# Attention with learned position bias: the low part of q and k formed in PSUM, and ScalarE's unit reordered

## What was changed

Low part: before, ScalarE copied the projection from PSUM twice, as `raw` (fp32) and as `hi` (fp32r), and VectorE wrote `lo = raw - hi`. Now TensorE adds a matmul with a scaled negative identity times `hi` to the projection in its bank, and ScalarE copies what is left as `lo`. `raw` is kept for q only. The masks of the low bits are made in place in `T3`, so that ScalarE's integer copy waits for the moves of the unit before. For tiles 0 and 1 of a unit VectorE takes the maximum over all 840 far columns in one reduce, and waits for ScalarE's copy of the tile first. ScalarE's order in a slot is new.

```diff
     def place_parts(sp, n, pp, i):
-        sp.wait_ge(lo_set, 4 * n + LOWS[i] + 1)
+        sp.wait_ge(proj_set, PJ * n + i + 1)
...
+    def pe_remainder(pe, n, i):
+        what, half = USES[i]
+        pe.wait_ge(hi_set, 4 * n + SPLITS[i] + 1)
+        pe.matmul(m.pM[:, :], m.minus["qk".index(what)][:, :], m.hi[half][:, :], start=False, stop=True,
+                  skip_group_check=True).then_inc(lo_mm, 1)
...
     def act_bytes(act, g):
         act.wait_ge(T_ready, g + 1)
-        ge(act, bits_ready, 2 * g)
+        ge(act, moved, 6 * g)
...
     def act_project(act, n, pp, i):
-            act.activation(m.raw[half][:, :], m.pM[:, :], ACT.Copy, scale=scale)
-            last = act.activation(m.hi[half][:, :], m.pM[:, :], ACT.Copy, scale=scale)
+            if what == "q":
+                act.activation(m.raw[half][:, :], m.pM[:, :], ACT.Copy, scale=scale)
+            act.activation(m.hi[half][:, :], m.pM[:, :], ACT.Copy, scale=scale).then_inc(hi_set, 1)
+            return
...
+    def act_remainder(act, n, i):
+        what, half = USES[i]
+        act.wait_ge(lo_mm, 4 * n + SPLITS[i] + 1)
+        act.activation(m.lo[half][:, :], m.pM[:, :], ACT.Copy,
+                       scale=DH ** -0.5 if what == "q" else 1.0).then_inc(proj_set, 1)
...
     def dve_top(dve, g, s, t, halves=(0, 1)):
+        if halves == (0, 1):
+            dve.wait_ge(S_ready, g * NB + t + 1)
+            dve.wait_ge(S_read, g * NB + t + 1)
+            dve.reduce_max(m.fmax[s % 2][:, t:t + 1], sl[:, 0:FAR], AX, negate=True).then_inc(S_max, 1)
+            return
...
     def dve_bits(dve, g):
-        for part, bits in ((m.high_bits, 0x201008), (m.low_bits, 0x040201)):
+        for part, bits in ((m.high_bits, 0x201008), (m.T3, 0x040201)):
...
-    def dve_low(dve, n, i):
-        half = USES[i][1]
-        dve.wait_ge(proj_set, PJ * n + i + 1)
-        dve.tensor_tensor(m.lo[half][:, :], m.raw[half][:, :], m.hi[half][:, :].bitcast(FP32), ALU.subtract).then_inc(lo_set, 1)
...
     PROJECT_AT = (0, 2, 6)
+    SPLIT_AT = (1, 4)
...
# TensorE, chunk c of a slot
+                if c in SPLIT_AT and pj and SPLIT_AT.index(c) < len(pj[2]) and pj[2][SPLIT_AT.index(c)] in SPLITS:
+                    pe_remainder(pe, pj[0], pj[2][SPLIT_AT.index(c)])
...
# ScalarE, a slot
             exp(2)
             if back:
-                act_shift(act, *back, (0, 1))
+                act_shift(act, *back, (2,))
             project(0)
+            if back:
+                act_shift(act, *back, (3,))
             exp(3)
-            if back:
-                act_shift(act, *back, (2, 3))
+            remainder(0)
             scores(0)
-            exp(4)
             if mid:
                 act_round(act, mid[0])
+            exp(4)
+            project(1)
             scores(1)
             if mid:
                 act_bytes(act, mid[0])
             exp(5)
-            project(1)
             if mid:
                 act_table(act, *mid)
+            remainder(1)
             exp(6)
             scores(2)
             exp(7)
             if after:
                 act_row(act, after[0])
             scores(3)
+            if after:
+                act_shift(act, *after, (0, 1))
             exp(8)
...
# VectorE, a slot
             top(0)
             top(1)
-            low(0)
             if mid:
                 dve_bits(dve, mid[0])
-            low(1)
             move(5)
```

More of the change, by code:

```diff
@@ L236, in near_attention @@
     loaded, tokens = [sem("loaded_even"), sem("loaded_odd")], sem("tokens")
-    proj_mm, proj_set, lo_set = sem("proj_mm"), sem("proj_set"), sem("lo_set")
+    proj_mm, proj_set, hi_set, lo_mm = sem("proj_mm"), sem("proj_set"), sem("hi_set"), sem("lo_mm")
     placed = [sem("placed_first"), sem("placed_second")]
@@ L243, in near_attention @@
     SHARE = {1: range(0, 1), 2: range(1, 4), 3: range(4, 6), 0: range(6, 8)}
-    LOWS = {0: 0, 1: 1, 4: 2, 5: 3}
+    SPLITS = {0: 0, 1: 1, 4: 2, 5: 3}
     LD = 3 * 16
@@ L257, in near_attention @@
     masks = {bit: part[:, :].bitcast(U8).rearrange("p (t w b) -> p t w b", w=W, b=4)[:, :, :, byte]
-             for part, bits in ((m.high_bits, (3, 4, 5)), (m.low_bits, (0, 1, 2))) for byte, bit in enumerate(bits)}
+             for part, bits in ((m.high_bits, (3, 4, 5)), (m.T3, (0, 1, 2))) for byte, bit in enumerate(bits)}
     def place(s):
@@ L284, in place_parts @@
             ge(sp, logits_ready, UP * CHUNKS * (n - 1))
-        sp.wait_ge(lo_set, 4 * n + LOWS[i] + 1)
+            apart(sp, spare)
+        sp.wait_ge(proj_set, PJ * n + i + 1)
         for h in range(2):
@@ L629, in _ @@
             pe_project(pe, 0, 0, i, 0, 1, 0)
+            if i in SPLITS:
+                pe_remainder(pe, 0, i)
         def turn_of(it, s):
@@ L657, in _ @@
             act_project(act, 0, 0, i)
+            if i in SPLITS:
+                act_remainder(act, 0, i)
         def slot(it, s, g):
@@ L665, in project, with remainder @@
                     act_project(act, pj[0], pj[1], pj[2][k])
+            def remainder(k):
+                if pj and k < len(pj[2]) and pj[2][k] in SPLITS:
+                    act_remainder(act, pj[0], pj[2][k])
             def exp(c):
@@ L720, in _ @@
     def _(dve):
-        for i in LOWS:
-            dve_low(dve, 0, i)
         def slot(it, s, g):
[L725 to L729, removed]
+            front, mid = unit(it, s, g, 0), unit(it, s, g, 1)
             def top(t, *halves):
@@ L779, in _ @@
         load_pair(sp, 1, 1)
-        for i in LOWS:
+        for i in SPLITS:
             place_parts(sp, 0, 0, i)
@@ L820, in __init__ @@
         self.steps = sb("steps", [128, 2 * PTS])
+        self.minus = two("minus", [128, 128], F32R)
         self.identR, self.onesR = sb("identR", [128, 128], F32R), sb("onesR", [128, 128], F32R)
@@ L826, in __init__ @@
         self.T, self.T3 = sb("T", [128, 4 * W]), sb("T3", [128, 4 * W], I32)
-        self.high_bits, self.low_bits = sb("high_bits", [128, 4 * W], I32), sb("low_bits", [128, 4 * W], I32)
+        self.high_bits = sb("high_bits", [128, 4 * W], I32)
         self.zs = [sb(f"zs{i}", [128, 4 * 512]) for i in range(4)]
@@ L901, in _ @@
                 link(dve.memset(last(t), -1000.0))
+            for t in m.fmax:
+                link(dve.memset(t[:, 4:6], -LOWEST))
             link(dve.memset(last(m.wX), 2.0 ** 100))
@@ L904, in _ @@
             link(dve.tensor_copy(m.identR[:, :], consts["ident"][:, :]))
+            for t, factor in zip(m.minus, (-float(DH) ** 0.5, -1.0)):
+                link(dve.tensor_scalar(t[:, :], consts["ident"][:, :], factor, None, ALU.mult))
             link(dve.tensor_scalar(m.onesR[:, :], consts["ident"][:, :], 0.0, 1.0, ALU.mult, ALU.add))
```

## The program it belongs to

```python
def _cope(q, sim, pos_emb):
    G = jax.nn.sigmoid(sim)
    P = jnp.flip(jnp.cumsum(jnp.flip(G, axis=-1), axis=-1), axis=-1)
    P = jnp.minimum(P, T_MAX - 1)                       # T_MAX = 64
    E = jnp.einsum('bnc,ct->bnt', q, pos_emb)
    w = P - jnp.floor(P)
    return w * take(E, ceil(P)) + (1.0 - w) * take(E, floor(P))

h = _layernorm(x) * (1 + ca) + sa
q, k, v = heads(h @ Wq), heads(h @ Wk), heads(h @ Wv)
sim = jnp.einsum('bid,bjd->bij', q, k) * scale
sim = sim + _cope(q, sim, pos_emb)
out = jnp.einsum('bij,bjd->bid', jax.nn.softmax(sim), v)
x = x + ga * (out @ Wout + b_out)
h = _layernorm(x) * (1 + cb) + sb
x = x + gb * experts(h)
```

## Where the time went without the edit

| what | value |
|---|---|
| time, median of 3 runs | 3110.18 us (3109.74 to 3110.99) |
| profiled execution, its own time | 3111.83 us |
| its span in the trace | 3110.2 us |
| TensorE (PE) busy | 2894.3 us, 93% |
| VectorE (DVE) busy | 2725.4 us, 88% |
| ScalarE (ACT) busy | 2154.3 us, 69% |
| GpSimd (POOL) busy | 684.3 us, 22% |
| mean granted TensorE clock | 0.979 |

### Its profile

One profiled execution on the slowest core, in us unless ns is written; L12 is line 12 of the kernel. 1 busy time (PEld: TensorE's weight loads), 2 busy tenths in 40 slices (PEclk: granted clock), 3 DMA queues, 4 the chain that ended last, 5 costly groups with the idle time before them and its releaser, 6 DMA issues. The chain is left out here.

```text
span 3110.2 us, 47293 instructions
## 1 busy us (share of the span) xinstructions
PE 2894.3 (93%) x11698; PEld 1734.5 (56%) x11698; DVE 2725.4 (88%) x5564; ACT 2154.3 (69%) x4246; POOL 684.3 (22%) x1160
## 2 busy tenths in 40 slices
PE   4599999999999999999999999999999998499998
PEld 4355555555555555555555555555555554255554
DVE  5499999999999999999999999999999999166666
ACT  2378878877777777777877777778877877133332
POOL 0022222222222222222222122222222222033333
PEclk8799999999999999999999999999999999799999
DMA  3322222222222222222222222222222220244442
GB/s 129 102 60 53 53 53 53 53 67 53 54 53 53 53 54 54 67 55 54 53 54 53 53 53 67 53 53 53 54 53 53 49 48 8 65 105 105 109 105 62
DMA packets 183269, 193.22 MB, mean 62 GB/s; under 512 B 20697, under 2 KB 123233, under 8 KB 181985
## 3 DMA queue, kind: packets, MB, share of 16 engines
q1 hardware_dynamic: 181472, 186.12, 24.9%
q0 software_dynamic: 1536, 4.20, 0.3%
HBM read 63.89 MB, written 25.69 MB: 29 GB/s over the span
## 5 line engine op out<-in xcount | busy, mean ns | idle before, releaser
L373 PE MATMUL n_pO<-n_pr,n_va 128*65 128x512 f32 x2048 | 1053.7, 596 | 27.6 <-ACT n_oraw L457 17.8
L451 ACT ACTIVATE n_pr<-n_pT 128x512 f32<-128x512 f32 x1024 | 614.0, 600 | 314.3 <-PE n_pT L359 257.1
L466 POOL TENSOR_TENSOR n_wX<-n_T,n_C 128x184 f32<-128x184 f32 x512 | 281.0, 549 | 1792.9 <-DVE n_T L503 1348.5
L336 PE MATMUL n_pS<-n_ks,n_qs 128*128 128x512 f32 x2048 | 601.4, 416 | 50.0 <-DVE n_fmax L496 21.6
L355 PE MATMUL n_pT<-n_qs,n_ks 128*128 128x512 f32 x1024 | 515.0, 584 | 0.0
L364 PEld LDWEIGHTS n_pT<-ident,n_zs 128*128 128x128 f32 x2048 | 247.2, 141 | 351.7 <-issue 351.3
L336 PEld LDWEIGHTS n_pS<-n_ks,n_qs 128*128 128x128 f32 x2048 | 359.3, 190 | 146.4 <-issue 91.7
L520 DVE COPY_PREDICATED n_X<-n_low_bits,n_X 128x720 f32<-128x720 uint8 (+2 forms) x384 | 416.6, 1085 | 18.0
L520 DVE COPY_PREDICATED n_X<-n_high_bits,n_X 128x608 f32<-128x608 uint8 (+2 forms) x384 | 370.4, 965 | 23.2 <-ACT n_X L411 21.5
L373 PEld LDWEIGHTS n_pO<-n_pr,n_va 128*65 128x65 f32 x2048 | 264.4, 136 | 219.5 <-issue 92.6
L493 DVE TENSOR_REDUCE n_fmax<-n_pS 128x1 f32<-128x512 f32 x512 | 346.7, 677 | 12.1 <-PE n_pS L336 12.0
(11 more groups left out here) (133 smaller groups left out, 3742.4 us busy)
## 6 DMA issues: line engine op xcount, KB each, us to landing
n_ks<-n_hi SPq DMA_DIRECT2D x256, 128.0 KB, 2.4
n_ks<-n_lo SPq DMA_DIRECT2D x256, 128.0 KB, 2.4
n_qs<-n_hi SPq DMA_DIRECT2D x128, 128.0 KB, 2.3
n_qs<-n_lo SPq DMA_DIRECT2D x128, 128.0 KB, 2.4
attnT_scratch<-n_oraw SPq DMA_DIRECT2D x128, 128.0 KB
aT<-attnT_scratch SPq DMA_DIRECT2D x32, 512.0 KB, 4.5
rc<-recip_scratch SPq DMA_DIRECT2D x64, 256.0 KB, 8.9
n_wd<-in_L_attn_Wkv_dram SPq DMA_DIRECT2D x64, 128.0 KB, 2.4
```

Of the source, the lines that this page charges most:

```text
L336: last = pe.matmul(m.pS[(s * NB + t) % 2][:, half * 512:half * 512 + 512], m.qs[pp][h][:, part * IW + t * 128:part * IW + (t + 1) * 128], ...
L373: pe.matmul(m.pO[0:DH + 1, 0:IW], m.va[pp][:, c, h, :], m.pr[c % RING][:, 0:IW], start=(c == 0), stop=(c == CHUNKS - 1)).then_inc(pv_done, 1)
L451: act.activation(m.pr[c % RING][:, 0:IW], m.pT[c % 2][:, 0:IW], ACT.Exp).then_inc(exp_done, 1)
L466: gp.tensor_tensor(wX[:, t, 0:W], T[:, t, :], C[:, t, 0:W], ALU.subtract).then_inc(w_made, 1)
```

## Measured

Change in run time: -1.8%.

The kernel after takes 3056.42 us, median of 4 runs (3053.56 to 3057.24), against 3109.96 us before (4 runs, 3107.86 to 3110.99). The ratio is 0.9823, 95% interval 0.9809 to 0.9838: 54 us less. The profiled execution took 3057.24 us, its span is 3055.6 us, and the mean granted TensorE clock is 0.978 (0.979 before).

The account below looks back on a forecast made before the run. VectorE was taken to set the pace, TensorE close behind and limiting afterwards. VectorE's 128 us less was capped at 48 us by TensorE (85 us idle, 37 us new work); keeping 40 us gave 3,070 us, range 3,035 to 3,112.

Parts of the forecast that it names:

- some 77 us of idle time that would go: TensorE, attention stage: idles 17 us in 500, some 85 us in all; most expected to go, against 37 us of work.
- VectorE, in its fixed order, is what sets the pace: Attention stage: VectorE, busy 476.58 of 500 us and waiting for very little, limits, with TensorE at 483.05 close behind.
- the price of a matmul: TensorE's scores matmuls: 117.6 us for 404, 0.29 us each, used to price the 128 new matmuls.
- a 6.8 us wait in 500: VectorE's largest wait, for ScalarE's rounding in the attention stage; rounding ahead of an exponential should shorten it.
- VectorE's 128 us: VectorE's attention work: loses 128 subtractions of 728 ns, 93 us, plus 35 us from merged reduces; 1.0 us a unit.
- can now wait for ScalarE's copy: VectorE's merged reduce over 840 columns may now wait for ScalarE's copy; no size given.
- TensorE's new work: Attention stage: TensorE gains 128 matmuls at 0.29 us each, 37 us.
- TensorE limits after the change: Attention stage: not all of VectorE's 128 us can come out, since TensorE then limits.
- The limit of 48 us for the gain: Attention stage: if all 85 us of TensorE's idle time went and 37 us of work came, 48 us would go.
- The rival: TensorE's 97% is all real work and its idle time stays; 37 us added, about 3,147 us; chance of slower 0.15.

## Afterwards

### Why the time was forecast nearly right, and partly for the wrong reason

The main cause: TensorE's fixed order of work sets the time of the attention stage, and the change took away 2.64 us of standing in each pair of heads and added 0.91 us of work; a pair, of which the stage has 32, went from 78.78 to 77.06 us. (Work is what TensorE's matmuls cost it from start to start; standing is the rest, in which it could have started the next one and did not.) Three waits made up the standing that went. Before its first transposes TensorE had waited 1.24 us a pair for ScalarE's last shifts, the four copies of 0.7 us in each unit that the transposes read. Before the first scores of a pair it had waited 0.86 us for the last DMA copies of k, which queued up behind VectorE's subtractions. Before other scores it had waited 0.62 us for a free bank. ScalarE's new order took the first away: with the order alone the kernel took 3076.4 us, 33 us less than before, and with only the four shifts put back in the kernel after it took 3092.8 us, 36 us more than the 3056.4 of the kernel after. The second is gone in each of the five kernels without VectorE's subtraction and stays in each of the three with it.

**The time.** Forecast were 3,070 us and 3,035 to 3,112; measured are 3056.4. The gain was put at 40 us and is 54. The forecast in effect set 37 us of new work against some 77 us of idle time that would go; by the starts of TensorE's matmuls they are 29 and 84. The second pair of figures is near by luck: the 77 were most of the 85 us that TensorE's records show as idle, while by its starts it stood 141 us, and half of what went (40 us) went by a way that was not weighed, the shifts.

**"VectorE, in its fixed order, is what sets the pace" was wrong.** It was argued from VectorE's 476.6 busy us in 500 and its small waits, with TensorE's 483 beside it called second. With the low parts made in PSUM alone, which frees VectorE of the same subtractions, the kernel took 3119 us, 9 us more than before. With the subtractions left out and nothing in their place it took 3081 us: 28 us for 85 us of VectorE's time. VectorE's slots with q became 0.3 to 0.6 us shorter in both; in the first kernel the other two slots of the pair gave all of it back, in the second 0.4 us of 1.2. And in the kernel after a second new matmul beside each of the 128 cost 34 us, at least its full time, so TensorE sets the pace there.

**What VectorE's subtraction held up was not weighed.** It mattered by when it was done. The copies of the first half of k waited for it until 12.4 us before the scores, against 18.5 us in the kernel after, so that they and those of the second half queued up, and TensorE waited for the last of them. The row of the scores in the trace of before named this (4.8 us of idle time in 500, 4.2 of them for the copy of the low part), and the prediction took only the price of a matmul from it. By the starts it is 0.86 us a pair, 28 us, about what the new matmuls then cost.

**The effect of ScalarE's order was mis-sized.** The prediction spoke only of rounding, and put a 6.8 us wait in 500 against it; the shifts were not weighed at all. Putting them back cost 36 us. The trace of before held the sign: 20.5 us in 93 waits of the transposes for ScalarE's shifts. It looked small since the wait is shown short: where the view gave 0.22 us TensorE had stood 0.38, as the modelled end of the matmul ahead covers the first part. Counted from start to start it is 1.24 us a pair, 40 us in all.

**VectorE's 128 us.** Its busy time fell by 81 (2725.4 to 2644.1). A subtraction holds VectorE for 0.67 us from start to start, not the 728 ns of its record, so 85 us go, not 93. The merged reduce takes 1027 ns, as worked out, but two reduces follow each other closer than their records add up to: 0.60 and 0.41 us from start to start, against 0.94 for one. That saves 0.06 us each and 16 us in all, not 35. The first mask now takes 641 ns on record instead of 548, 12 us more in all. The three make 89 us less; the other 8 us were not traced.

**The merged reduce.** That it "can now wait for ScalarE's copy" was right: 13.6 us of such waits in 500. Alone, in the kernel before, it made it 8 us slower.

**TensorE's new work** was put at 37 us, from 0.29 us of busy time for each matmul; from start to start one takes 0.229 us, which is 0.91 us a pair and 29 us in all. That TensorE limits after the change was right: its busy share went to 98%. The limit of 48 us for the gain was wrong, since it took TensorE's recorded idle time of 85 us for all its standing. By starts it stood 4.42 us a pair, 141 us, and what went was 84 us; 84 less 29 gives the 55.

**The rival**, TensorE's work added in full and its idle time unchanged, 3,147 us, did not come, not even with the low parts alone (3119 us): there too the wait for k's copies went, and 0.87 us of standing a pair against 0.91 us of work.

**What stays open.** Between the new order alone (3076.4) and the kernel after (3056.4) lie 20 us, which the low parts and the merged reduce bring together. By the ledger TensorE stands 1.56 us a pair less there: 0.85 for k's copies, which go with the subtraction, some 0.4 for the score banks and some 0.4 at the value matmuls; 0.91 us of work is added. Which of the low parts and the merged reduce brings the last two was not tried, nor were rounding and the second projection moved without the shifts, nor the subtraction moved earlier in VectorE's order.

### What to carry to other kernels

Where two engines are both nearly full, add up one engine's work from start to start and see whether work and standing make the period. The engine whose standing accounts for every change is the one to serve; relief of the other counts only where the first had waited for it. Then look at who answers it late, and sort its waits by the place in the order where they fall: here a few 0.7 us copies of ScalarE, which is busy for 79% of the stage, cost 36 us by standing too late in its order, more than the 28 us that all the subtractions taken off VectorE gained, and a subtraction done late held up copies and through them TensorE. Parts of such a change have to be timed together, as two of them were each slower alone.

### What the runs showed of the hardware

An fp32r matmul of 512 columns holds TensorE for 0.229 us, an fp32 one for two times 0.429, 3.7 times as long, though the records of their instructions read 0.39 and 0.59 us. The Trainium skill, page "FP8 and Floating Point Precision", section "TensorE Precision Notes", has a true fp32 matmul take four passes through the array; the ratio of 3.7 is near it. The 128 new matmuls, on fp32r operands, cost 29 us in all; at the fp32 cost of two times 0.429 us it would be 110 us, an estimate.

A recorded wait of TensorE was too short: in the unit shown 0.22 us for 0.38 stood, and over the stage the waits for the shifts add up to 20.5 us in the view and to 40 us from start to start.

The sixteen DMA copies for the two halves of k went out one after the other, about one every 0.64 us: in the kernel before, with the two low parts 1.51 us apart, the last started 8.1 us after the low part that it carries was written, and took 2.4 us to land. In the kernel after, with the two 7.43 us apart, it started 4.4 us after.
